# Narrow attention on four 64x64 tiles of TensorE: scores, masks and maxima as quarter products, with half-swapped mask copies

## The chip, the cores and the metric

The kernel runs on one core of one Trainium2 chip (trn2). The metric is the device time of one execution in microseconds (us). A measurement of this kernel before gave 1554.16 us as the median of three executions, from 1553.24 to 1557.32.

## What is computed

Eight samples of 256 tokens with 128 channels pass through four layers. Each layer adds a gated cross attention to a context of 512 tokens and then a gated feed-forward part. The change touches the attention of the third and the fourth layer ("layer two" and "layer three", counted from 0), which have 16 heads of 8 channels. Layer two adds a bias by position and a mask given by the input, and its softmax has a sink of 1; layer three has a triangular mask and a padding mask:

```python
# layer two
scores = jnp.einsum('bhqd,bhkd->bhqk', Q, K) * scale + bias
scores = jnp.where(mask[:, None, :, :] == 0, -jnp.inf, scores)
m = jnp.max(scores, axis=-1, keepdims=True)
e = jnp.exp(scores - m)
out = jnp.einsum('bhqk,bhkd->bhqd', e / (1.0 + jnp.sum(e, axis=-1, keepdims=True)), V)
# layer three
energy = jnp.where(padding_mask[:, None, None, :] & tri_mask[None, None, :, :],
                   jnp.einsum('bhse,bhke->bhsk', qh, kh) * scale, neg)
out = jnp.einsum('bhsk,bhke->bhse', jax.nn.softmax(energy, axis=-1), vh)
```

## The kernel before

The program is a sequence of phases. `narrow_attention` (L1540) is one of them and is built twice, for layer two (about 815 to 1065 us) and layer three (about 1255 to 1530 us). Each phase gives every engine its own list of instructions; the engines meet only at semaphores, so the order in which an engine's list is written is the order in which it works.

Queries, keys and biases are cut into bf16 parts and stacked as rows of the operands `q_op` and `k_op`: up to 60 rows for one head. Two heads sit side by side, head j = 0 on partitions 0 to 63 and j = 1 on partitions 64 to 127 (`GROUP_ROWS` is 64). A product of one head therefore uses one row half of the 128x128 array with all 128 columns, and two products on different row halves can run at the same time.

The work goes in steps of which a sample has 16 (`step`, L1811). TensorE's part of a step has four pieces, and the two kinds of them belong to different samples, since the maxima of a sample run 13 steps (`LAG`) ahead of its scores:

- `score` (L1777): for two heads and two blocks of 128 keys, four products of 256 columns into the bank pair `psE[s % 2]`, head j in its own bank. Keys are the output partitions. The row maximum is subtracted by three more rows of the operands. It waits until ScalarE has read this bank pair two steps earlier (`exped`).
- `mask` (L1791): adds the mask to the scores in the bank, as a product of the identity with `maddT`, the mask with keys on partitions. As a product on one row half sees only 64 keys, each head needs one product on either half, of 512 columns each. A step has four: first (head 0, half 0) and (head 1, half 1), and after the maxima (head 1, half 0) and (head 0, half 1), behind a wait on `half_masked`, so that two row halves never write the same bank at a time. The last one releases ScalarE (`scored`).
- `maximum` (L1762): for two heads, one product each of 128 queries with 512 keys into `psM[j]`. It waits until VectorE has read the bank in the step before (`max_read`).
- `weigh` (L1797): four products of f32 on four column strips of 32 (each runs as two passes), which weigh the values with the exponentials of four heads of an earlier quad.

VectorE reads both `psM` banks in each step, adds the mask with queries on partitions (`madd`) and takes the row maximum (L1978). Twice per sample it splits the turned maxima into bf16 parts, which SP and POOL copy into `q_op` by DMA (L1638); once per sample it normalises and adds the result. ScalarE takes the exponential of a whole bank pair (L1921, 128 x 1024). POOL makes `madd` and `maddT` of a sample (L1694). SP's queue holds, per sample, the loads of masks, keys and query rows and the maxima rows, with waits between them (L1676). At some steps TensorE also turns maxima, turns outputs, projects, and makes the values of the next sample. In the first 13 steps of a layer there are no scores and masks yet, and in its last 13 steps there are no maxima any more.

Of the kernel before, what the change touches and what calls it, by code (L numbers as in the profile page):

```python
# [13 lines left out]
P = 128  # L14
# [1525 lines left out]
def narrow_attention(nc, io, res, cfg):  # L1540
# [9 lines left out]
    with Phase(nc, cfg.name) as ph:  # L1550
# [10 lines left out]
        maddT = [ph.sb(f"maddT{i}", [P, KT, S], BF16) for i in range(RING)]  # L1561
        mx = [ph.sb(f"mx{i}", [P, HEADS * QT]) for i in range(RING)]
# [28 lines left out]
        masked, half_masked = ph.sem("masked"), ph.sem("half_masked")  # L1591
# [49 lines left out]
        with ph.block() as block:  # L1641
            @block.sync
            def _(sp):
# [17 lines left out]

                def maxima(v, r, half):
                    sp.wait_ge(max_split, (2 * v + half + 1) * n_split)
                    maxima_rows(sp, r, half, 0, max_in)
# [7 lines left out]
                for j in range(2):  # L1672
                    load_queries(1, 1, j)
                maxima(0, 0, 0)
                maxima(0, 0, 1)
                for v in range(2, B):  # L1676
# [6 lines left out]
                    load_queries(v, r, 1)  # L1683
                    maxima(v - 1, (r - 1) % RING, 1)
# [43 lines left out]
            def _(pe):  # L1728
# [33 lines left out]
                def maximum(v, r, s, j, first):  # L1762

                    n = QT * s + j
                    if not (first and n < 2):
                        pe.wait_ge(max_read, v * HEADS * QT + n - 1)
                    group = slice(j * GROUP_ROWS, j * GROUP_ROWS + rows)
                    pe.matmul(psM[j][:], q_op[r][group, s // 2, s % 2 * P:(s % 2 + 1) * P], k_op[r][group, s // 2, :],  # L1768
                              start=True, stop=True).then_inc(max_scored, 1)
# [7 lines left out]
                def score(w, r, s, first):  # L1777
# [6 lines left out]
                    for k in range(2):  # L1784
                        at = (s % 2 * 2 + k) * P
                        for j in range(2):
                            group = slice(j * GROUP_ROWS, j * GROUP_ROWS + rows + 3)
                            pe.matmul(psE[s % 2][:, j, k, :], k_op[r][group, s // 2, at:at + P], q_op[r][group, s // 2, :],  # L1788
                                      start=(k == 0), stop=False, skip_group_check=True)

                def mask(r, s, j, row_group, last):  # L1791

                    group = slice(row_group * GROUP_ROWS, (row_group + 1) * GROUP_ROWS)
                    return pe.matmul(psE[s % 2][:, j, :, :], res.identb[group, :], maddT[r][group, s % 2 * 2:s % 2 * 2 + 2, :],  # L1794
                                     start=False, stop=last, skip_group_check=True)
# [15 lines left out]
                def step(v, r, turn, inner=False):  # L1811
# [7 lines left out]
                    for s in range(HEADS if take_max else LAG):  # L1819
# [3 lines left out]
                        if take_exp:  # L1823
                            if es == 0:
                                pe.wait_ge(masked, 2 * (w + 1))
                            score(w, at, es, first)
                            mask(at, es, 0, 0, False)
                            mask(at, es, 1, 1, False).then_inc(half_masked, 1)
# [3 lines left out]
                        if take_exp:  # L1832
                            pe.wait_ge(half_masked, w * HEADS + es + 1)
# [1111 lines left out]
```

## Time and profile before

| | us |
|---|---|
| median of three executions | 1554.16 |
| profiled execution, its own time | 1553.39 |
| its span, from the first to the last instruction | 1551.4 |
| TensorE busy with products | 1375.9 |
| VectorE busy | 1052.1 |
| ScalarE busy | 796.0 |
| POOL busy | 678.7 |

The granted clock of TensorE was 0.923 of full speed over the whole span. Products are pipelined: a group of products that start together lasts longer than the time until the next group starts, so the starts, not the lengths, tell what a product costs. In a row of the timeline, xN means N instructions of one kind taken together, the duration runs from the first start to the last end, and brackets give the idle time of that engine just before and what ended it. Weight loads stand apart from the products (PEld) and overlap them. Idle time of an engine that doesn't set the end costs nothing.

### The profile page before, as it was taken

The numbers are of one execution on the slowest core, as the hardware profiler recorded it, in microseconds if no ns is written. First come the engines' busy times: TensorE is split into PE (matmuls) and PEld (weight loads), VectorE is DVE, ScalarE is ACT, GpSimd is POOL, SyncE is SP. The second block draws the span as 40 slices with busy tenths as digits, with TensorE's granted clock in tenths as the row PEclk, the third lists the DMA queues.
The fourth block names the chain that finished last, engine by engine and source line by source line (L and its number), as shares of the span: only waits on it lengthen the run. The fifth ranks groups of instructions, "written<-read, shape, count | busy, mean of one in ns | idle before, by whom it ended". The sixth has DMA issues, their size and how long they took to land. (4 is left out here: it accounts for less than half of the span.)

```text
span 1551.4 us, 29898 instructions
## 1 busy us (share of the span) xinstructions
PE 1375.9 (89%) x10332; PEld 739.9 (48%) x10332; DVE 1052.1 (68%) x3269; ACT 796.0 (51%) x1144; POOL 678.7 (44%) x542
## 2 busy tenths in 40 slices
PE   6999968658999999999648999999899769999995
PEld 4444454525666666666422333333577613333332
DVE  4988844166676667666478777774566788787766
ACT  2777723336565666654243555556443216555553
POOL 4776613514676667667432422320310073543300
PEclk8999978958999999999776999999899869999997
DMA  4556644535431444220134533420400032322200
GB/s 147 192 223 225 232 143 162 158 118 221 153 138 55 150 150 157 65 107 1 24 80 97 95 79 71 96 45 2 89 13 1 1 55 40 65 47 45 40 6 28
DMA packets 90456, 147.89 MB, mean 95 GB/s; under 512 B 18305, under 2 KB 63516, under 8 KB 86727
## 3 DMA queue, kind: packets, MB, share of 16 engines
q1 hardware_dynamic: 82752, 116.50, 26.5%
q10 hardware_dynamic: 2688, 25.56, 4.3%
q0 software_dynamic: 4880, 4.04, 1.3%
q8 instruction: 82, 1.34, 0.4%
q14 instruction: 54, 0.44, 0.1%
HBM read 93.66 MB, written 45.11 MB: 89 GB/s over the span
## 5 line engine op out<-in xcount | busy, mean ns | idle before, releaser
L1978 DVE CUSTOM_DVE_ANT_0 a_junk<-a_psM,a_madd 128x512 bf16<-128x512 f32 x512 | 332.0, 683 | 83.6 <-issue 81.1
L1921 ACT ACTIVATE a_probs<-a_psE 128x1024 f32<-128x1024 f32 x256 | 262.0, 1023 | 197.1 <-PE a_psE L1794 197.0
L2387 DVE TENSOR_REDUCE a_mx<-a_psM 128x1 f32<-128x512 f32 x236 | 148.1, 668 | 124.4 <-PE a_psM L2211 124.4
L1794 PE MATMUL a_psE<-a_maddT,res_identb 64*128 64x512 bf16 x1024 | 223.5, 386 | 1.7
L1768 PE MATMUL a_psM<-narrow_k_op,narrow_q_op 57*128 57x512 bf16 (+1 forms) x512 | 151.4, 408 | 28.0 <-DVE a_mx L1978 16.7
L2348 ACT ACTIVATE a_probs<-a_psE 128x1024 f32<-128x1024 f32 x128 | 130.8, 1024 | 85.8 <-PE a_psE L2233 82.5
L1638 POOL DMA_DIRECT2D narrow_q_op<-a_max_parts x96 | 50.3, 529 | 279.1 <-DVE a_max_parts L1991 279.0
L2181 POOL TENSOR_TENSOR a_half_sum<-a_probs 128x1024 f32<-128x1024 f32 x64 | 150.8, 2356 | 32.6 <-ACT a_probs L2348 32.6
L1805 PE MATMUL a_psO<-a_probs,narrow_values 128*32 128x256 f32 x2048 | 162.8, 392 | 1.1 <-ACT a_probs L1921 1.1
L2229 PE MATMUL a_psE<-a_qT,a_kT 64*128 64x256 f32 x1024 | 133.9, 381 | 0.0
L2245 PE MATMUL a_psO<-a_probs,a_values 128*64 128x256 f32 x1024 | 124.6, 385 | 0.8 <-ACT a_o_raw L2332 0.8
L2369 DVE RECIPROCAL a_o_raw<-a_o_raw 128x256 f32<-128x256 f32 x64 | 111.4, 1741 | 11.0 <-ACT a_o_raw L2332 11.0
L2229 PEld LDWEIGHTS a_psE<-a_qT,a_kT 64*128 64x128 f32 x1024 | 98.9, 190 | 19.7 <-issue 2.4
L1788 PE MATMUL a_psE<-narrow_q_op,narrow_k_op 60*128 60x256 bf16 (+1 forms) x1024 | 103.0, 277 | 1.0 <-DMA narrow_q_op<-a_max_parts 0.9
L204 POOL TENSOR_SCALAR res_xn<-res_X,res_mv,n_rstd 128x128 f32<-128x128 f32 x20 | 17.2, 868 | 189.4 <-DVE n_rstd L190 189.4
L1300 DVE SCALAR_TENSOR_TENSOR res_X<-f2e_psY,f_combine,res_X 128x128 f32<-128x128 f32 x256 | 71.6, 344 | 37.6 <-PE f2e_psY L1238 37.6
L2168 POOL TENSOR_TENSOR a_OT<-a_o_raw 128x256 f32<-128x256 f32 x64 | 46.6, 729 | 104.9 <-DVE a_o_raw L2369 104.9
L2245 PEld LDWEIGHTS a_psO<-a_probs,a_values 128*64 128x64 f32 x1024 | 68.0, 136 | 51.1 <-issue 20.6
L1768 PEld LDWEIGHTS a_psM<-narrow_k_op,narrow_q_op 57*128 57x128 bf16 (+1 forms) x512 | 41.1, 96 | 106.9 <-DVE a_mx L1978 88.2
L2185 POOL TENSOR_TENSOR a_key_sum<-a_half_sum 128x512 f32<-128x512 f32 x64 | 81.2, 1268 | 9.0
L1805 PEld LDWEIGHTS a_psO<-a_probs,narrow_values 128*32 128x32 f32 x2048 | 41.0, 108 | 80.1 <-issue 76.3
L1238 PEld LDWEIGHTS f2e_psY<-f_w,f2e_hT 128*128 128x128 f32 x512 | 65.6, 191 | 26.0 <-issue 25.2
(379 smaller groups left out, 2518.4 us busy)
## 6 DMA issues: line engine op xcount, KB each, us to landing
wide_k<-a_k_stage SPq DMA_DIRECT2D x32, 512.0 KB, 2.6
a_k_part<-wide_k SPq DMA_DIRECT2D x64, 256.0 KB, 3.4
wide_v<-a_v_stage SPq DMA_DIRECT2D x24, 512.0 KB
a_kT<-wide_k ACTq DMA_DIRECT2D x6, 2048.0 KB
a_values<-wide_v ACTq DMA_DIRECT2D x6, 2048.0 KB, 8.9
keys<-a_parts SPq DMA_DIRECT2D x96, 64.0 KB, 1.9
narrow_k_op<-keys SPq DMA_DIRECT2D x30, 192.0 KB
narrow_q_op<-a_y_parts SPq DMA_DIRECT2D x180, 32.0 KB
```

Source lines behind the costliest of these rows:

```text
L1768: pe.matmul(psM[j][:], q_op[r][group, s // 2, s % 2 * P:(s % 2 + 1) * P], k_op[r][group, s // 2, :], start=True, stop=True).then_inc(max_s ...
L1788: pe.matmul(psE[s % 2][:, j, k, :], k_op[r][group, s // 2, at:at + P], q_op[r][group, s // 2, :], start=(k == 0), stop=False, skip_group_c ...
L1794: return pe.matmul(psE[s % 2][:, j, :, :], res.identb[group, :], maddT[r][group, s % 2 * 2:s % 2 * 2 + 2, :], start=False, stop=last, skip ...
L1805: last = pe.matmul(psO[32 * j:32 * j + 32, g, :], values[r][:, t, h, :], probs[:, h % (2 * QUAD), t, :], start=(s == 0 and t == 0), stop=( ...
L1921: act.activation(probs[:, head:head + 2, k:k + 2, :], psE[es % 2][:], ACT.Exp).then_inc(exped, 1)
L1978: dve.tensor_tensor_reduce(junk[j][:], psM[j][:], madd[r][:, t, :], 1.0, -3.0e38, ALU.add, ALU.max, mx[r][:, max_place(h, t):max_place(h, ...
L2181: pool.tensor_tensor(half_sum[:], probs[p % 2][:, :, 0:2, :], probs[p % 2][:, :, 2:4, :], ALU.add).then_inc(halved, 1)
L2229: pe.matmul(psE[half][:, j, k, :], kT[r][group, p, at:at + P], qT[r][group, p, :], start=(k == 0), stop=False, skip_group_check=True)
L2245: pe.matmul(psO[j * WIDE_E:(j + 1) * WIDE_E, 0, :], values[r][:, k, at:at + WIDE_E], probs[p % 2][:, j, k, :], start=(k == 0), stop=False, ...
L2348: act.activation(probs[p % 2][:, :, 2 * half:2 * half + 2, :], psE[half][:], ACT.Exp).then_inc(exped, 1)
L2369: dve.reciprocal(o_raw[p % 2][:, 1, :], o_raw[p % 2][:, 1, :]).then_inc(inverted, 1)
L2387: dve.tensor_reduce(mx[r][:, at:at + 1], max_bank(2 * p + t, j, first), AX.X, ALU.max).then_inc(max_read, 1)
```

## The change

Every product of scores, masks and maxima is split by output columns into two halves of 64, each with a tile position of its own, so that a row half and a column half make four quarters of the array. A step has eight score products of 256 columns, four mask products of 512 and four maximum products of 512. For the masks, head j stays on row half j for both halves of the keys: the identity's 64x64 block is loaded, and the 64 keys that lie on the other partition half come from `maddT_cross`, a copy of `maddT` with its partition halves swapped. SP makes this copy for each sample by two DMAs of 128 KB, behind a wait on `masked`; TensorE waits on `crossed` where it waited on `masked`. The order in a step becomes scores, masks, maxima, weighing; the wait on `half_masked` goes.

```diff
--- before.py
+++ after.py
@@ -1559,6 +1559,7 @@
         cT = [ph.sb(f"cT{i}", [P, S2]) for i in range(RING)]
         madd = [ph.sb(f"madd{i}", [P, QT, S2], BF16) for i in range(RING)]
         maddT = [ph.sb(f"maddT{i}", [P, KT, S], BF16) for i in range(RING)]
+        maddT_cross = [ph.sb(f"maddT_cross{i}", [P, KT, S], BF16) for i in range(RING)]
         mx = [ph.sb(f"mx{i}", [P, HEADS * QT]) for i in range(RING)]
         max_rest = ph.sb("max_rest", [HALF * QT, P])
         max_parts = [ph.sb(f"max_parts{i}", [HALF * QT, 3, P], BF16) for i in range(2)]
@@ -1588,7 +1589,7 @@
         query_made, bias_scaled, bias_made, row_done = (ph.sem(n) for n in ("query_made", "bias_scaled", "bias_made", "row_done"))
         mask_in = [ph.sem(f"mask_in{i}") for i in range(RING)]
         loaded = [ph.sem(f"loaded{i}") for i in range(RING)]
-        masked, half_masked = ph.sem("masked"), ph.sem("half_masked")
+        masked, crossed = ph.sem("masked"), [ph.sem(f"crossed{i}") for i in range(RING)]
         max_scored, max_read = ph.sem("max_scored"), ph.sem("max_read")
         max_turned, max_split = ph.sem("max_turned"), ph.sem("max_split")
         max_in, max_in_other = ([ph.sem(f"{n}{i}") for i in range(2)] for n in ("max_in", "max_in_other"))
@@ -1659,6 +1660,13 @@
                     sp.wait_ge(split, 4 * (u // 2) + 4)
                     query_rows(sp, u, r, j)
 
+                def cross_masks(u, r):
+
+                    sp.wait_ge(masked, 2 * (u + 1))
+                    for j in range(2):
+                        sp.dma_start(maddT_cross[r][(1 - j) * GROUP_ROWS:(2 - j) * GROUP_ROWS],
+                                     maddT[r][j * GROUP_ROWS:(j + 1) * GROUP_ROWS]).then_inc(crossed[r], 16)
+
                 def maxima(v, r, half):
                     sp.wait_ge(max_split, (2 * v + half + 1) * n_split)
                     maxima_rows(sp, r, half, 0, max_in)
@@ -1671,6 +1679,8 @@
                 load_keys(1, 1)
                 for j in range(2):
                     load_queries(1, 1, j)
+                for u in range(2):
+                    cross_masks(u, u)
                 maxima(0, 0, 0)
                 maxima(0, 0, 1)
                 for v in range(2, B):
@@ -1681,6 +1691,7 @@
                     load_queries(v, r, 0)
                     maxima(v - 1, (r - 1) % RING, 0)
                     load_queries(v, r, 1)
+                    cross_masks(v, r)
                     maxima(v - 1, (r - 1) % RING, 1)
                 maxima(B - 1, (B - 1) % RING, 0)
                 maxima(B - 1, (B - 1) % RING, 1)
@@ -1765,8 +1776,11 @@
                     if not (first and n < 2):
                         pe.wait_ge(max_read, v * HEADS * QT + n - 1)
                     group = slice(j * GROUP_ROWS, j * GROUP_ROWS + rows)
-                    pe.matmul(psM[j][:], q_op[r][group, s // 2, s % 2 * P:(s % 2 + 1) * P], k_op[r][group, s // 2, :],
-                              start=True, stop=True).then_inc(max_scored, 1)
+                    n = GROUP_ROWS
+                    for c in range(2):
+                        last = pe.matmul(psM[j][c * n:(c + 1) * n, :], q_op[r][group, s // 2, s % 2 * P + c * n:s % 2 * P + (c + 1) * n], k_op[r][group, s // 2, :],
+                                         start=True, stop=True, tile_position=(j * n, c * n))
+                    last.then_inc(max_scored, 1)
 
                 def turn_maxima(v, r, half):
                     if cfg.q_bias and r == 0 and half == 0:
@@ -1783,16 +1797,22 @@
                         pe.wait_ge(exped, w * HEADS + s - 1)
                     for k in range(2):
                         at = (s % 2 * 2 + k) * P
-                        for j in range(2):
-                            group = slice(j * GROUP_ROWS, j * GROUP_ROWS + rows + 3)
-                            pe.matmul(psE[s % 2][:, j, k, :], k_op[r][group, s // 2, at:at + P], q_op[r][group, s // 2, :],
-                                      start=(k == 0), stop=False, skip_group_check=True)
-
-                def mask(r, s, j, row_group, last):
-
-                    group = slice(row_group * GROUP_ROWS, (row_group + 1) * GROUP_ROWS)
-                    return pe.matmul(psE[s % 2][:, j, :, :], res.identb[group, :], maddT[r][group, s % 2 * 2:s % 2 * 2 + 2, :],
-                                     start=False, stop=last, skip_group_check=True)
+                        for j, c in ((0, 0), (0, 1), (1, 0), (1, 1)):
+                            n = GROUP_ROWS
+                            group = slice(j * n, j * n + rows + 3)
+                            pe.matmul(psE[s % 2][c * n:(c + 1) * n, j, k, :], k_op[r][group, s // 2, at + c * n:at + (c + 1) * n], q_op[r][group, s // 2, :],
+                                      start=(k == 0), stop=False, tile_position=(j * n, c * n), skip_group_check=True)
+
+                def mask(r, s):
+
+                    n = GROUP_ROWS
+                    for j in range(2):
+                        group = slice(j * n, (j + 1) * n)
+                        for c in range(2):
+                            keys = maddT[r] if c == j else maddT_cross[r]
+                            last = pe.matmul(psE[s % 2][c * n:(c + 1) * n, j, :, :], res.identb[group, group], keys[group, s % 2 * 2:s % 2 * 2 + 2, :],
+                                             start=False, stop=True, tile_position=(j * n, c * n), skip_group_check=True)
+                    last.then_inc(scored, 1)
 
                 def weigh(w, r, quad, t, first):
                     if t == 0:
@@ -1822,17 +1842,12 @@
                         first = not inner and v == (0 if s >= LAG else 1)
                         if take_exp:
                             if es == 0:
-                                pe.wait_ge(masked, 2 * (w + 1))
+                                pe.wait_ge(crossed[at], 32 * (w // RING + 1))
                             score(w, at, es, first)
-                            mask(at, es, 0, 0, False)
-                            mask(at, es, 1, 1, False).then_inc(half_masked, 1)
+                            mask(at, es)
                         if take_max:
                             for j in range(2):
                                 maximum(v, r, s, j, not inner and v == 0)
-                        if take_exp:
-                            pe.wait_ge(half_masked, w * HEADS + es + 1)
-                            mask(at, es, 1, 0, True)
-                            mask(at, es, 0, 1, True).then_inc(scored, 1)
 
                         quad, t = es // QUAD - 1, es % QUAD
                         if quad >= 0 and take_exp:
```

## Rows read from the trace of the kernel before

**Rows 1.** The page, part 1: busy time, share of span, instructions.

```profile
PE 1375.9 (89%) x10332; PEld 739.9 (48%) x10332; DVE 1052.1 (68%) x3269; ACT 796.0 (51%) x1144; POOL 678.7 (44%) x542
```

**Rows 2.** Windows: busy us of PE, PEld, DVE, ACT, POOL; clock; DMA.

```profile
900.00:960.00 60.00, 58.46 (x594) 22.66 (x594) 47.05 (x211) 34.26 (x40) 20.78 (x16) 1.00 0.43 90
...
1380.00:1440.00 60.00, 57.85 (x590) 22.08 (x584) 44.98 (x203) 33.68 (x38) 23.74 (x22) 1.00 0.29 51
```

**Rows 3.** Timeline of PE from 900.9 us: start, duration, product.

```profile
900.61 0.40 PE L1805 MATMUL a_psO<-a_probs,narrow_values 128*32 128x256 f32 x4
900.94 0.39 PE L1788 MATMUL a_psE<-narrow_q_op,narrow_k_op 60*128 60x256 bf16 x4
...
901.39 0.61 PE L1768 MATMUL a_psM<-narrow_k_op,narrow_q_op 57*128 57x512 bf16 x2
...
902.15 0.64 PE L1805 MATMUL a_psO<-a_probs,narrow_values 128*32 128x256 f32 x8
902.72 0.39 PE L1788 MATMUL a_psE<-narrow_q_op,narrow_k_op 60*128 60x256 bf16 x4
902.95 0.38 PE L1794 MATMUL a_psE<-a_maddT,res_identb 64*128 64x512 bf16 x2
903.17 0.40 PE L1768 MATMUL a_psM<-narrow_k_op,narrow_q_op 57*128 57x512 bf16 x2
903.39 0.39 PE L1794 MATMUL a_psE<-a_maddT,res_identb 64*128 64x512 bf16 x2
903.71 0.64 PE L1805 MATMUL a_psO<-a_probs,narrow_values 128*32 128x256 f32 x8
904.28 0.28 PE L1775 MATMUL a_psX<-res_ident,a_mx 128*16 128x128 f32 x1
```

**Rows 4.** Timeline of DVE, same stretch.

```profile
901.81 0.69 DVE L1978 CUSTOM_DVE_ANT_0 a_junk<-a_psM,a_madd 128x512 bf16<-128x512 f32 x1 [0.25 <-issue]
...
902.43 0.68 DVE L1978 CUSTOM_DVE_ANT_0 a_junk<-a_psM,a_madd 128x512 bf16<-128x512 f32 x1
...
903.04 0.08 DVE L1978 DVE_READ_ACCUMULATOR2_ANT a_mx<- 128x1 f32 x1
```

**Rows 5.** Waits from 840 to 1040 us: total, times, longest.

```profile
PEld a_psM L1768 <- DVE a_mx L1978: 26.4, 64, 1.5
```

**Rows 6.** Timeline of POOL in layer two.

```profile
906.26 1.54 POOL L1638 DMA_DIRECT2D narrow_q_op<-a_max_parts  x3 [13.41 <-DVE a_max_parts L1991]
...
918.26 3.63 POOL L1702 TENSOR_SCALAR a_maddT<-a_maskT 128x1024 bf16<-128x1024 int32 x1
...
937.57 1.54 POOL L1638 DMA_DIRECT2D narrow_q_op<-a_max_parts  x3 [13.41 <-DVE a_max_parts L1991]
```

**Rows 7.** Timeline of PE at the end of layer three.

```profile
1522.72 1.93 PE L1805 MATMUL a_psO<-a_probs,narrow_values 128*32 128x256 f32 x32 [0.55 <-ACT a_probs L1921]
```

**Rows 8.** Groups by line and form, weight loads: count, busy us, mean ns.

```profile
L2229 PEld LDWEIGHTS a_psE<-a_qT,a_kT 64*128 64x128 f32 x1024 | 98.9, 190 | 19.7 <-issue 2.4
L2245 PEld LDWEIGHTS a_psO<-a_probs,a_values 128*64 128x64 f32 x1024 | 68.0, 136 | 51.1 <-issue 20.6 <-ACT a_probs L2348 3.0
...
L1794 PEld LDWEIGHTS a_psE<-a_maddT,res_identb 64*128 64x128 bf16 x1024 | 51.5, 94 | 48.7 <-PE a_psE L1794 41.3
L1805 PEld LDWEIGHTS a_psO<-a_probs,narrow_values 128*32 128x32 f32 x2048 | 41.0, 108 | 80.1 <-issue 76.3 <-ACT a_probs L1921 2.8
```

**Rows 9.** Timeline of PEld from 471.9 us.

```profile
471.80 1.64 PEld L2258 LDWEIGHTS a_psX<-ahead_wo,a_OT 128*128 128x128 f32 x14
```

**Rows 10.** Timeline of PE in the last steps of layer three.

```profile
1509.15 0.84 PE L1794 MATMUL a_psE<-a_maddT,res_identb 64*128 64x512 bf16 x4
...
1510.72 0.84 PE L1794 MATMUL a_psE<-a_maddT,res_identb 64*128 64x512 bf16 x4
```

**Rows 11.** Timeline of SP's queue in layer two.

```profile
924.75 3.97 SPq L1618 DMA_DIRECT2D narrow_q_op<-a_y_parts  x6
937.31 2.08 SPq L1638 DMA_DIRECT2D narrow_q_op<-a_max_parts  x3
```

## The prediction

> **What bounds the kernel now.** I read the page first: TensorE is the busiest engine, 89% of the span [rows 1]. The change touches only the narrow attention, which is built twice (layer two, about 815 to 1065 us, and layer three, about 1255 to 1530 us), so next come two 60 us stretches of these stages, one of each layer [rows 2]: TensorE is busy 58.46 and 57.85 of 60 us at a granted clock of 1.00, VectorE about 46, ScalarE 34, and DMA stays below half. TensorE is the first suspect, but a busy TensorE can be one that waits between products, so the timeline decides.
>
> The reader should follow one head step in it [rows 3]. From 902.72 to 904.28 a step runs without a wait: scores 0.23 us, first masks 0.22, both maxima 0.22 (they start together), second masks 0.32, and weighing 0.57 until the next start. That is 1.56 us. The 0.32 is 0.22 of products and 0.10 of draining before the tiles change shape. The step before it, from 900.94, took 1.78: its two maxima started at 901.39 and were not done as a pair, because the second had to wait until VectorE had read the same bank. That wait is named in the list of waits: 26.4 us in 64 places in 200 us [rows 5]. Its cause is VectorE's own pace [rows 4]. It begins to read 0.42 us after the product starts (901.39 to 901.81), the second read begins 0.62 later, and its result is written at 903.12 (903.04 and 0.08): 1.73 us after the products. The next second maximum starts at 903.17, that is 1.78 after the first. So two limits alternate: a TensorE step of 1.56 and a VectorE round of 1.78, 3.34 for two. A whole sample takes 31.3 us (906.26 to 937.57) [rows 6]: sixteen steps, the transposes and projections between them, and VectorE's splitting and normalising.
>
> **The masks.** Before, each of the four 512-column mask products of a step has 64 rows and 128 output columns; only two run at a time, as one sits on each row half. After, each of the four has its own 64x64 quarter, so they need 0.22 us in all, not 0.44. The swapped copies make this possible: each row half of the array has to meet the mask of both halves of the keys. Saving: 0.22 us of TensorE per step.
>
> **Scores and maxima.** They become eight and four instructions, from four and two. Each quarter still streams 2 x 256 or 512 columns, the same as a half did, so their time stays 0.23 and 0.22 as long as four quarters run side by side. I see no reason for a gain: no column less is streamed. No row shows a product split both by rows and by columns. The nearest are pairs on two row halves (0.22 for two of 512 columns [rows 3]) and the weighing on four column strips: 32 products of it took 1.93 us, 8 took 0.64 [rows 3, 7], so (1.93 - 0.64) / 6 = 0.215 us for four at once. Both directions overlap alone; I take it that they do together. The other end, two quarters with the same rows one after another, is a rival below.
>
> **More loads.** A step had 8 weight loads for scores, masks and maxima, all of 128 bf16 columns; it will have 16 of 64. A load of 128 bf16 columns takes 94 ns, of 32 f32 columns 108, of 64 f32 columns 136, of 128 f32 columns 190 [rows 8]. So 64 bf16 columns lie between 94 and 136 when seen alone, and what counts is how fast they follow each other: 14 loads of 128 f32 columns took 1.64 us [rows 9], (1.64 - 0.19) / 13 = 0.11 each, or 0.055 for 64 columns; bf16 has half the bytes. In the weighing, loads hide behind the products: the first pass costs 0.64 - 0.40 = 0.24 (0.40 is the length of four that start together, 900.61 [rows 3]), later ones 0.215. I take this: 0.02 us per step, for the first set that nothing covers. Ends: 0, and 16 x 0.055 - 0.67 = 0.21 if all loads go one by one (0.67 is the streaming of scores, masks and maxima after the change).
>
> The row on the loads is peculiar: 128 bf16 columns load faster than 32 f32 ones. The Trainium skill, "TensorEngine Tiling (Array Packing)", Restrictions and Gotchas, says that column tiling turns off the fast weight load, which speaks against this change; the Trainium skill, "TensorE: Matmul & The Clock Gate", LDWEIGHTS (loading the stationary operand), gives columns / 1.2 ns, 53 ns for 64, so 16 loads would be 0.85 us, and in line they would outlast the streaming. The Trainium skill's same page, Part 3, has loads overlap running products only where the row group differs. By that rule of the Trainium skill the weighing's loads, whose strips share all rows, could not hide; the trace has them hidden at 0.215 us a pass.
>
> **The order.** The maxima move behind all the masks. So "scored" comes earlier, and ScalarE (busy 34.26 of 60 us) gets its work sooner; it isn't late anywhere. A maximum that waits now holds up only the weighing and what follows, no longer the second masks of its own step. The wait on half_masked goes too. Where there are no maxima it is visible: in the last 13 steps of a layer the four masks start at 1509.15 and the step takes 1.57 (1509.15 to 1510.72), with all four masks lasting 0.84 [rows 10]; two pairs in a row would need 0.22 + 0.39 = 0.61, so about 0.22 is that wait.
>
> **The copies.** Two DMAs of 128 KB per sample, issued on SP behind the wait for the masks. SP has issued the last query rows of a sample at 928.72 and then idles to 937.31 [rows 11]; the masks of that sample were made by 921.89 [rows 6]. So the new wait finds its masks made and 8.6 us for two issues of about 0.5 us; queued behind it are only the maxima rows of the next half. TensorE needs the copies more than a sample later. At nothing, unless the masks came 7 us later.
>
> **The sum.** TensorE's own step goes from 1.56 to 1.34, with the loads 1.36. VectorE's round stays. Write a pair of steps: products at 0; the first maximum of the next step can go at 1.36, VectorE reads it at 1.78 just after it has finished (1.73); the second goes at 1.78; weighing, scores and masks follow it by 0.32 + 0.57 + 0.45, so the next pair starts at 3.12 to 3.14, in place of 3.34. The pair gains one saving, not two: the other step is VectorE's. A step in which VectorE also splits or normalises is VectorE's as well, so I take 7 of 16 steps as TensorE's. Per layer there are 8 x 16 = 128 steps with maxima, the first 13 without masks: 115 x 7/16 = 50 steps x 0.20 = 10.0 us. The last 13 steps have no VectorE round: 0.22 of products and 0.22 of the wait, less 0.02, is 0.42 x 13 = 5.5 us. Together 15.5 per layer, 31 for both. From the profiled execution's 1553.4 (its span of 1551.4 and 2.0 around it; 0.8 below the median of 1554.2) this gives **1522 us**.
>
> **Rivals.** *Loads in line.* All 16 loads of a step follow each other at 0.055: the step is 1.34 + 0.21 = 1.55, as before. The steps with maxima gain nothing; in the last 13 (12 loads, 0.66 against 0.45 of streaming) 0.44 - 0.21 = 0.23 is left: 2 x 13 x 0.23 = 6 us, 1547. For it: twice the loads, and not of the quick kind. Against: the weighing hides its own. The rules of the Trainium skill on loads, cited above, would give the same.
>
> *Quarters that share rows take turns.* Then scores 0.46, masks 0.44, maxima 0.44, drain 0.10, weighing 0.57: 2.01 us, longer than VectorE's round, in each of 115 steps against a mean of 1.67; 0.34 x 115 = 39 per layer, the last 13 steps as before: 1553 + 78 = 1631, slower. It decides from the point where a step passes 1.67, that is 0.33 above 1.34. For it: no row shows a quarter. Against: strips with the same rows do overlap [rows 7]. The Trainium skill, "TensorE: Matmul & The Clock Gate", Part 3, lists 16 tiles split both ways at 10.6 times; no run here shows it.
>
> *VectorE follows.* If its round shrank with TensorE's step, all 115 steps would gain 0.20: 2 x (23 + 5.5) = 57, 1496. Against: its reads are back to back at 0.62 with a fixed 0.42 ahead of them [rows 4].
>
> **Chances.** Forecast 0.72 (its own range 1514 to 1535, from 5 to 9 of 16 steps and loads of 0 to 0.08); loads in line 0.12; taking turns 0.11; VectorE follows 0.05. What a measurement of this kernel tells from no change is about 0.3%, 4.7 us: faster is below 1549.5. Loads in line lies near that bound, 0.07 of it faster and 0.05 the same. Faster 0.84, same 0.05, slower 0.11. The range leaves out taking turns and VectorE's following: 1512 to 1550.
>
> **What would show it.** Right: four masks that start within some 0.03 us and are followed 0.32 later by weighing; a head step of 1.34 to 1.36 beside one of 1.78; the wait of the maxima on VectorE longer than 26.4 us per 200; last steps of 1.12 to 1.15; a sample of about 29.9 us. Wrong: score pairs 0.2 us apart (turns), gaps between masks and maxima with loads in them (loads in line), a granted clock under 1.00 where waiting has grown, or a wait on the crossed copies.

## The result, and the profile after

The changed kernel takes 1527.5 us (median of eight, 1522.3 to 1531.8) where the kernel before took 1553.7 on the same chip: a ratio of 0.983, 95% interval 0.981 to 0.985 (one further execution, outside these eight, took 1537.4). That is 26 us less; the forecast was 31 less, 1522. The profiled execution took 1527.0 us, its span is 1525.2 and the granted clock over the span 0.917 (before 0.923).

The busy times of the page stand against [rows 1], the windows of the same two stretches against [rows 2] (columns as there; the last window is used further down).

```profile
PE 1341.1 (88%) x11868; PEld 745.1 (49%) x11868; DVE 1051.3 (69%) x3269; ACT 796.6 (52%) x1144; POOL 679.5 (45%) x542
```

```profile
900.00:960.00 60.00, 55.28 (x796) 22.82 (x794) 47.74 (x219) 35.60 (x40) 20.87 (x16) 1.00 0.48 100
1380.00:1440.00 60.00, 56.36 (x792) 23.12 (x784) 47.68 (x217) 35.32 (x40) 25.61 (x26) 0.97 0.34 60
862.00:870.00 8.00, 5.46 (x71) 1.84 (x71) 3.33 (x17) 3.42 (x5) 0.00 (x0) 0.79 0.28 66
```

VectorE, ScalarE and POOL do the same work as before, TensorE is busy 35 us less. It stays the busiest engine, but in 60 us of layer two it is now idle for 4.7 us, three times as long as before.

The timeline of PE in layer three, two steps without a transpose or projection between them; it answers to [rows 3].

```profile
1352.13 0.41 PE L1803 MATMUL a_psE<-narrow_q_op,narrow_k_op 51*64 51x256 bf16 x8
1352.38 0.38 PE L1813 MATMUL a_psE<-a_maddT,res_identb 64*64 64x512 bf16 x1
1352.38 0.38 PE L1813 MATMUL a_psE<-a_maddT_cross,res_identb 64*64 64x512 bf16 x2
1352.38 0.38 PE L1813 MATMUL a_psE<-a_maddT,res_identb 64*64 64x512 bf16 x1
1352.60 0.39 PE L1781 MATMUL a_psM<-narrow_k_op,narrow_q_op 48*64 48x512 bf16 x4
1352.91 0.64 PE L1825 MATMUL a_psO<-a_probs,narrow_values 128*32 128x256 f32 x8
1353.48 0.41 PE L1803 MATMUL a_psE<-narrow_q_op,narrow_k_op 51*64 51x256 bf16 x8
...
1353.94 0.85 PE L1781 MATMUL a_psM<-narrow_k_op,narrow_q_op 48*64 48x512 bf16 x4
1354.73 0.64 PE L1825 MATMUL a_psO<-a_probs,narrow_values 128*32 128x256 f32 x8
1355.30 0.41 PE L1803 MATMUL a_psE<-narrow_q_op,narrow_k_op 51*64 51x256 bf16 x8
```

The four masks start together at 1352.38 and the maxima follow 0.22 later, so four quarters run side by side. TensorE's step is 1.35 us (1352.13 to 1353.48), where it was 1.56. The next one is 1.82: its four maxima are not done together (0.85 long, followed by the weighing 0.79 after their start, not 0.31), as VectorE has not read the second bank. The pair takes 3.17, where it took 3.34.

Where the time went is read from first and last starts of the maximum's products, in a view by line: count, shortest/median/longest ns, first and last start, form. First before, then after; in each the first line is layer two, the second layer three.

```profile
L1768 PE MATMUL a_psM<-narrow_k_op,narrow_q_op x256: 376/377/631, 816.5 to 1059.4; 57*128 57x512 bf16 x128
L1768 PE MATMUL a_psM<-narrow_k_op,narrow_q_op x256: 376/377/631, 1257.9 to 1498.8; 48*128 48x512 bf16 x128
```

```profile
L1781 PE MATMUL a_psM<-narrow_k_op,narrow_q_op x512: 376/377/633, 814.3 to 1052.9; 57*64 57x512 bf16 x171
L1781 PE MATMUL a_psM<-narrow_k_op,narrow_q_op x512: 376/377/633, 1246.5 to 1477.5; 48*64 48x512 bf16 x171
```

Layer three's stretch goes from 240.9 to 231.0 us (9.9 less; forecast 10.0), layer two's from 242.9 to 238.6 (4.3 less; forecast 10.0). From the last maximum to the last weighing it is 20.1 where it was 25.5, 5.4 less in either layer (forecast 5.5). So what is missing, 5.7 us, lies in one place: the steps with maxima of layer two. The list of waits from 840 to 1040 us (total, times, longest) says what came in:

```profile
PEld a_psM L1781 <- DVE a_mx L1993: 34.5, 70, 1.5
PE a_psE L1803 <- DMA narrow_q_op<-a_max_parts: 5.1, 3, 2.5
```

The wait on VectorE has grown from 26.4 [rows 5], as foretold. The second line is new in size. In the same list of the kernel before it was 0.9 us in one place:

```profile
PE a_psE L1788 <- DMA narrow_q_op<-a_max_parts: 0.9, 1, 0.9
```

TensorE's first scores of a half sample wait for the maxima rows that SP and POOL copy into `q_op`. The three waits, and what one does to the products behind it, in the timeline of PE (brackets: idle time and what ended it):

```profile
865.94 0.41 PE L1803 MATMUL a_psE<-narrow_q_op,narrow_k_op 60*64 60x256 bf16 x8 [2.54 <-DMA narrow_q_op<-a_max_parts]
...
867.76 0.64 PE L1803 MATMUL a_psE<-narrow_q_op,narrow_k_op 60*64 60x256 bf16 x8
868.19 0.63 PE L1813 MATMUL a_psE<-a_maddT,res_identb 64*64 64x512 bf16 x1
...
926.04 0.41 PE L1803 MATMUL a_psE<-narrow_q_op,narrow_k_op 60*64 60x256 bf16 x8 [0.62 <-DMA narrow_q_op<-a_max_parts]
...
956.95 0.41 PE L1803 MATMUL a_psE<-narrow_q_op,narrow_k_op 60*64 60x256 bf16 x8 [1.97 <-DMA narrow_q_op<-a_max_parts]
```

After the idle 2.54 us the scores take 0.43 (867.76 to 868.19) instead of 0.24: the granted clock from 862 to 870 us is 0.79 (the last of the windows above), where it was 1.00 before, so for part of this stretch TensorE runs at its lower level of 1.2 GHz. The queue of SP and the instructions of POOL show why the rows come late:

```profile
919.39 2.06 SPq L1639 DMA_DIRECT2D narrow_q_op<-a_max_parts  x3
```

```profile
946.08 3.63 POOL L1712 TENSOR_SCALAR a_madd<-a_mask 128x1024 bf16<-128x1024 int32 x1 [10.41 <-DMA a_maskT<-in_maskT]
949.79 3.63 POOL L1713 TENSOR_SCALAR a_maddT<-a_maskT 128x1024 bf16<-128x1024 int32 x1
953.48 1.61 POOL L1639 DMA_DIRECT2D narrow_q_op<-a_max_parts  x3
```

At 919.37 VectorE has split the maxima, SP issues its rows to 921.45, and the first score can start at 926.04, 4.6 us after that. In the kernel before the same rows were used like this:

```profile
922.30 2.08 SPq L1638 DMA_DIRECT2D narrow_q_op<-a_max_parts  x3
```

```profile
929.02 0.40 PE L1788 MATMUL a_psE<-narrow_q_op,narrow_k_op 60*128 60x256 bf16 x4
```

They were issued from 922.30 to 924.38 and used at 929.02, also 4.6 us after the issue, but with a wait too short for the list (0.1 us): the cover from the split (922.27) was 6.75 us, now it would be 6.05 (919.37 to 925.42). The semaphore events of the two traces, which mark each landing, have the last rows down at 928.9 before and at 925.8 after. At 953.48 there is a second cause: POOL first makes the masks, and issues its rows 4.5 us after SP did (948.96). The scores start 1.9 us after POOL's last issue (955.09 to 956.95), and by the semaphore events SP's rows were down at 955.1 and POOL's at 956.7, so this wait is mostly POOL's. The longest wait, half of the 5.1 us, is of the first kind: SP issued these rows by 859.0, and they and POOL's landed at 865.5 and 865.7, 6.5 us after SP's last issue.

### The profile page after: what moved, and what is told of

It reads as the page before. It is cut to its first block and busy times, and to the rows that moved or that the text cites. A ratio compares the mean times of both kernels' runs of the same rounds, so it can differ in the third digit from the quotient of the medians.

```text
span 1525.2 us, 33002 instructions
## 1 busy us (share of the span) xinstructions
PE 1341.1 (88%) x11868; PEld 745.1 (49%) x11868; DVE 1051.3 (69%) x3269; ACT 796.6 (52%) x1144; POOL 679.5 (45%) x542
## 5 line engine op out<-in xcount | busy, mean ns | idle before, releaser
L1781 PE MATMUL a_psM<-narrow_k_op,narrow_q_op 57*64 57x512 bf16 (+1 forms) x1024 | 168.2, 419 | 33.5 <-DVE a_mx L1993 21.5
L1803 PE MATMUL a_psE<-narrow_q_op,narrow_k_op 60*64 60x256 bf16 (+1 forms) x2048 | 110.2, 287 | 5.5 <-DMA narrow_q_op<-a_max_parts 5.4
L1781 PEld LDWEIGHTS a_psM<-narrow_k_op,narrow_q_op 57*64 57x64 bf16 (+1 forms) x1024 | 49.2, 108 | 121.0 <-DVE a_mx L1993 107.0
L1813 PE MATMUL a_psE<-a_maddT,res_identb 64*64 64x512 bf16 x512 | 104.0, 388 | 0.0
L1813 PE MATMUL a_psE<-a_maddT_cross,res_identb 64*64 64x512 bf16 x512 | 102.0, 388 | 0.0
L1803 PEld LDWEIGHTS a_psE<-narrow_q_op,narrow_k_op 60*64 60x64 bf16 (+1 forms) x2048 | 38.9, 106 | 86.8 <-issue 70.4
```

What stands on the lines that cost most here:

```text
L1781: last = pe.matmul(psM[j][c * n:(c + 1) * n, :], q_op[r][group, s // 2, s % 2 * P + c * n:s % 2 * P + (c + 1) * n], k_op[r][group, s // 2, :],
L1803: pe.matmul(psE[s % 2][c * n:(c + 1) * n, j, k, :], k_op[r][group, s // 2, at + c * n:at + (c + 1) * n], q_op[r][group, s // 2, :], start= ...
L1813: last = pe.matmul(psE[s % 2][c * n:(c + 1) * n, j, :, :], res.identb[group, group], keys[group, s % 2 * 2:s % 2 * 2 + 2, :], start=False, ...
```

## The experiments

Ratios are to the kernel before on the same chip, with 95% intervals. "Stretch" is first to last maximum as above, from the profiled execution.

**The masks alone.** Scores and maxima stay whole, on the changed kernel:

```diff
-    for c in range(2):
-        last = pe.matmul(psM[j][c * n:(c + 1) * n, :], ..., tile_position=(j * n, c * n))
+    pe.matmul(psM[j][:], q_op[r][group, s // 2, s % 2 * P:(s % 2 + 1) * P], k_op[r][group, s // 2, :], ...)
...
-        for j, c in ((0, 0), (0, 1), (1, 0), (1, 1)):
-            pe.matmul(psE[s % 2][c * n:(c + 1) * n, j, k, :], ..., tile_position=(j * n, c * n), ...)
+        for j in range(2):
+            pe.matmul(psE[s % 2][:, j, k, :], k_op[r][group, s // 2, at:at + P], q_op[r][group, s // 2, :], ...)
```

> Only the masks stay on four quarters; scores and maxima go back to halves of 64 rows by 128 columns. Theory (a change of tile shape drains the array, 0.10 us each as before weighing): two more changes in a step, scores to masks and masks to maxima, so TensorE's step is 1.34 + 0.20 = 1.54 us, as long as the 1.56 of the kernel before; the steps with maxima gain next to nothing, the last 13 steps of a layer keep 0.35 each, 9 us in all: about 1544 (1538 to 1550). Rival (halves and quarters mix without a drain, and fewer loads are better): the step is 1.34 to 1.36, about 1525.

Measured: 1549.7 us, ratio 0.999 (0.996 to 1.001). Timeline of PE, one step in layer three:

```profile
1361.35 0.39 PE L1799 MATMUL a_psE<-narrow_q_op,narrow_k_op 51*128 51x256 bf16 x4
1361.67 0.40 PE L1809 MATMUL a_psE<-a_maddT,res_identb 64*64 64x512 bf16 x1
...
1362.01 0.39 PE L1779 MATMUL a_psM<-narrow_k_op,narrow_q_op 48*128 48x512 bf16 x2
...
1362.90 0.39 PE L1799 MATMUL a_psE<-narrow_q_op,narrow_k_op 51*128 51x256 bf16 x4
```

From scores to masks it takes 0.32, from masks to maxima 0.34, where neighbours of one shape take 0.23 and 0.22: each change of tile shape costs about 0.10. The step is 1.55, as before. So the eight scores and four maxima gain nothing themselves; they are there so that the shape stays the same from the scores to the maxima, and without them nearly all is lost. The Trainium skill, "TensorEngine Tiling (Array Packing)", Key Properties, says that a change of tiling mode drains TensorE; the trace agrees, with 0.10 us.

**The order alone,** on the kernel before: the maxima go behind both mask pairs, and the wait on `half_masked`, which stays, now stands between the pairs with nothing to cover it.

```diff
-                        if take_max:
-                            for j in range(2):
-                                maximum(v, r, s, j, not inner and v == 0)
...
+                        if take_max:
+                            for j in range(2):
+                                maximum(v, r, s, j, not inner and v == 0)
```

> The kernel before with nothing but the new order: scores, all four masks, maxima, weighing; halves as before, with the wait on half_masked between the mask pairs. Theory (the order is no gain by itself; the saving is in the quarter masks): that wait is no longer covered by the maxima, 0.22 us, so TensorE's step is 1.56 + 0.22 = 1.78, equal to VectorE's round, against a mean of 1.67 before: 0.11 x 115 = 13 us per layer at most, about 1570 (1558 to 1582). Rival (the gain comes from giving ScalarE its scores ahead of the maxima): 1530 to 1550, and no wait of ScalarE that grows.

Measured: 1574.0 us, ratio 1.012 (1.009 to 1.016). Timeline of PE in layer three:

```profile
1380.99 0.39 PE L1788 MATMUL a_psE<-narrow_q_op,narrow_k_op 51*128 51x256 bf16 x4
1381.22 0.83 PE L1794 MATMUL a_psE<-a_maddT,res_identb 64*128 64x512 bf16 x4
1381.89 0.38 PE L1768 MATMUL a_psM<-narrow_k_op,narrow_q_op 48*128 48x512 bf16 x2
...
1382.78 0.39 PE L1788 MATMUL a_psE<-narrow_q_op,narrow_k_op 51*128 51x256 bf16 x4
```

The masks take 0.67 (1381.22 to 1381.89): 0.44 of products and 0.23 of the wait that [rows 10] showed. The step is 1.79 without any help of VectorE. In this kernel the order is only good with quarters.

**The old order with quarters,** on the changed kernel: scores, maxima, masks.

```diff
                             score(w, at, es, first)
-                            mask(at, es)
                         if take_max:
                             for j in range(2):
                                 maximum(v, r, s, j, not inner and v == 0)
+                        if take_exp:
+                            mask(at, es)
```

> The changed kernel with the maxima between scores and masks, all still on quarters. Theory (VectorE's round decides in half of the steps, ScalarE is never late): TensorE's step stays 1.36; a maximum that waits for VectorE now also holds up the masks, which costs ScalarE's slack only: 1526 to 1532, no more than 0.4% from the changed kernel. Rival (the place of the maxima matters, as ScalarE gets its work later): 1540 or more, with the wait of scores on ScalarE above 4.5 us per 200.

Measured: 1532.4 us, ratio 0.987 (0.985 to 0.989), 5 to 6 us above the changed kernel, at the upper end of what was expected. Layer three's stretch is 235.3 (1249.3 to 1484.6), 4.3 more. In the timeline of PE a late maximum now holds up the masks of its own step:

```profile
1362.14 0.41 PE L1803 MATMUL a_psE<-narrow_q_op,narrow_k_op 51*64 51x256 bf16 x8
1362.38 0.86 PE L1781 MATMUL a_psM<-narrow_k_op,narrow_q_op 48*64 48x512 bf16 x4
1362.84 0.40 PE L1813 MATMUL a_psE<-a_maddT,res_identb 64*64 64x512 bf16 x1
...
1363.08 0.38 PE L1813 MATMUL a_psE<-a_maddT,res_identb 64*64 64x512 bf16 x1
```

The pair is 3.16 here too (1360.79 to 1363.95), so clean steps (those with nothing but the four pieces) don't pay for the order. The rest would lie in steps with other work in them, which was not taken apart.

**Is VectorE's round the limit?** In both kernels VectorE reads half of each bank in layer three, which shortens its round while TensorE's work stays the same:

```diff
-  t = s % 2
+  t, cut = s % 2, S if cfg.q_bias else 0
...
-  dve.tensor_tensor_reduce(junk[j][:], psM[j][:], madd[r][:, t, :], ...
+  dve.tensor_tensor_reduce(junk[j][:, cut:S2], psM[j][:, cut:S2], madd[r][:, t, cut:S2], ...
```

> The kernel before, with VectorE reading 256 of the 512 keys of each maximum in layer three (the keys that layer three's masks can allow lie in the second half of the 512; layer two is left alone). Theory (two limits alternate, TensorE's step of 1.56 us and VectorE's round of 1.78): the round falls to about 1.2, so every step of layer three is TensorE's; its stretch from the first to the last maximum, 240.9 us, loses 0.11 x 115 = 13 us and a few of VectorE's splitting: 222 to 230; whole kernel about 1538. Rival (VectorE is not a limit): below 4 us.

> The changed kernel with the same cut of VectorE's reads in layer three. Theory: with the round out of the way the change saves 0.20 to 0.22 us in every step, 23 to 25 us from the first to the last maximum of layer three, against 9.9 as it is: 199 to 206 us beside 222 to 230 of the kernel before with the same cut; whole kernel about 1501. Rival (loads or TensorE's own limits hold the quarters back, not VectorE): the difference of the two cut kernels in this stretch stays near 10 us.

Measured: 1527.1 us, ratio 0.982 (0.979 to 0.986), for the kernel before, and 1494.3, ratio 0.961 (0.958 to 0.965), for the changed one. Layer three's stretch in the first and in the second:

```profile
L1768 PE MATMUL a_psM<-narrow_k_op,narrow_q_op x256: 376/376/631, 1253.3 to 1471.3; 48*128 48x512 bf16 x128
```

```profile
L1781 PE MATMUL a_psM<-narrow_k_op,narrow_q_op x512: 376/376/633, 1245.8 to 1444.2; 48*64 48x512 bf16 x171
```

That is 218.0 and 198.4: with a short round the change is worth 19.6 us in this stretch, with the full round 9.9. VectorE's round takes half of TensorE's saving. 218.0 lies below what was expected: before the change VectorE already cost 22.9 us here, not 13. In the second kernel layer two, whose code is that of the changed kernel, has a stretch of 244.3 and waits of 8.2 us for maxima rows in 840 to 1040. So this wait differs from one execution to the next, and a single profile of layer two is good to some 6 us only (238.6 and 244.3 for the same code; 242.9 and 243.8 for that of the kernel before). The 5.7 us that layer two fell short by are no larger than that. That the rows cost them has to come from the runs below.

**Do POOL's masks make the rows late?** The loads of a sample's masks go one sample ahead (the first line stands ahead of the loop), so that POOL has made the masks long before:

```diff
+                load_masks(2, 2)
...
-                    load_masks(v, r)
+                    if v + 1 < B:
+                        load_masks(v + 1, (v + 1) % RING)
```

> The changed kernel, with layer two's masks loaded one sample earlier in SP's queue, so that POOL makes them right after the second half of maxima rows and not while the first half of the next is due. Theory (layer two fell short by some 5 us because its first scores wait for maxima rows that POOL issues only after its masks): the wait of scores on the DMA of maxima rows, 5.1 us in 200, goes to below 1, layer two takes 4 to 6 us less: 1522 (1520 to 1524). Rival (the rows come late for another reason, such as the copies in SP's queue, or layer two is slower by its clock): 1526 to 1529, waits as they were.

Measured: 1527.2 us, ratio 0.983 (0.981 to 0.985): no gain, the expectation missed. POOL's and PE's timeline:

```profile
919.93 1.60 POOL L1639 DMA_DIRECT2D narrow_q_op<-a_max_parts  x3 [6.15 <-DVE a_max_parts L2008]
```

```profile
926.60 0.41 PE L1805 MATMUL a_psE<-narrow_q_op,narrow_k_op 60*64 60x256 bf16 x8 [0.91 <-DMA narrow_q_op<-a_max_parts]
```

POOL now idles and issues its rows with the split, yet the scores still start 4.9 us after SP's last issue (921.73). Five waits from 820 to 960 us add up to 5.5, where the changed kernel's four add up to 5.4; in 840 to 1040, the stretch of the expectation, 3.5 us are left of 5.1. The wait that was POOL's went from 1.97 to 0.81, but another grew from 0.26 to 2.05, so POOL was one part, and not what set the time. The other theory is that the rows stand behind the loads of masks, keys, positions and query rows, which the DMA engines are still moving.

**Take the mask loads out of that stretch.** They are issued behind the copies, after the second maxima rows of a sample, not between the first and the second:

```diff
                 maxima(0, 0, 0)
+                load_masks(2, 2)
                 maxima(0, 0, 1)
...
-                    load_masks(v, r)
...
                     cross_masks(v, r)
+                    if v + 1 < B:
+                        load_masks(v + 1, (v + 1) % RING)
```

> The changed kernel, with layer two's masks again loaded one sample ahead, but placed in SP's queue behind the first half of maxima rows and the mask copies, where the queue's transfers have run out, and no longer ahead of the keys. Theory (with the masks loaded early POOL was on time, yet the maxima rows still landed 4.4 to 4.9 us after their issue, because 1 MB of masks and the sample's other loads were queued on the DMA engines ahead of them): the rows land within 2 us or so, the wait of scores on them goes from 5.1 us per 200 to below 1, layer two's stretch from the first to the last maximum from 238.6 us to 232 to 235; whole kernel about 1521. Rival (the small rows are slow whatever is queued): waits as they were, 1527.

Measured: 1520.3 us, ratio 0.979 (0.976 to 0.982), about 7 us below the changed kernel by the ratios. The list of waits holds no wait of the scores on these rows any more. In the DMA view, 905 to 930 us in 40 slices, each digit is the busy share of the DMA engines in tenths; first the changed kernel, then this one:

```profile
DMA  0000899999929799992865565632232122118920
```

```profile
DMA  5789696464556423110001122228749999400000
```

The changed kernel issues its rows at 919.39 (24th digit), into engines busy for 5 to 6 tenths; this one does so into nearly idle ones, as its SP and PE timelines show:

```profile
914.62 2.06 SPq L1639 DMA_DIRECT2D narrow_q_op<-a_max_parts  x3
```

```profile
920.58 0.41 PE L1805 MATMUL a_psE<-narrow_q_op,narrow_k_op 60*64 60x256 bf16 x8
```

These are the first scores that need the rows, two steps behind the making of the values. They come 3.9 us after the last issue (916.68) and don't wait. By the semaphore events the rows were down at 917.9, 1.3 us after the last issue, where the changed kernel's took 4.2 to 4.3. Layer two's stretch is 233.4 (813.1 to 1046.5), 9.5 less than before: by this profile the forecast's 10.0 is there as soon as this wait is gone, and the times, whose intervals hardly meet, agree with about 7 of it. The mask copies are in SP's queue in the changed kernel and in this one, so they are not what made the rows late.

The packets in the traces show the order in which they moved. The six query loads issued just ahead of the rows are 384 packets of 512 bytes, SP's rows 24 of 256. In the changed kernel the query loads' packets start from 918.9 to 923.5 and the rows' from 921.1 to 924.0, among the last of them and behind. With the mask loads moved, the query loads' have all started by 916.0 and the rows' run from 916.0 to 917.4. So the rows stood behind query loads that were late themselves: from their first issue to their first packet it took 6.8 us (from 912.17) against 4.8 here (from 906.52). The Trainium skill, "DMA: Bandwidth & Descriptors", Queues, rings and completion order, says that each DMA engine takes a queue's descriptors in the order of the ring. That fits SP's rows. POOL's rows, on a queue of their own, moved as late (921.2 to 924.0), so the order in one queue is not the whole of it; on which engines they stood was not measured.

**Spread the maxima,** against VectorE's round. The first maximum goes ahead of the scores, the second behind the masks, and the pieces of the two heads alternate so that both row halves stay busy:

```diff
+  score_waits(w, es, first)
+  maximum(v, r, s, 0, first_max)
+  score_half(at, es, 1, 0)
+  score_half(at, es, 1, 1)
+  score_half(at, es, 0, 0)
+  mask_half(at, es, 1)
+  score_half(at, es, 0, 1)
+  mask_half(at, es, 0).then_inc(scored, 1)
+  maximum(v, r, s, 1, first_max)
```

> The changed kernel with the two row halves of the array out of step: half 0 does its maximum, scores, masks; half 1 its scores, masks, maximum. Each half streams as many columns as before, but the two maxima come 0.43 us apart, so VectorE reads the first while the second is made. Theory (VectorE's round is 0.42 of delay and two reads; spread out, the delay is covered and 1.24 is left, below TensorE's 1.36): the steps with maxima become TensorE's, 1.36 to 1.45 each; 0.2 x 57 = 11 us per layer less, about 1505 (1500 to 1515). Rival (a product that waits for its row half holds up those of the other half, as they go out in order): 1527 or more.

Measured: 1509.8 us, ratio 0.972 (0.967 to 0.977). Layer three's stretch is 218.5 (1237.4 to 1455.9), 12.5 less than in the changed kernel.

The same with the masks one sample ahead:

> Both, staggered halves and masks loaded one sample earlier in layer two. Theory (the two are apart: the faster the steps, the more layer two's first scores wait for POOL's maxima rows): 5 to 8 us below the staggered kernel alone, about 1498. Rival: the same as the staggered kernel.

Measured: 1503.4 us, ratio 0.966 (0.963 to 0.970). By the medians it is 6.4 below the run above, but the intervals overlap and two of the four executions above took 1504.3 and 1504.9, so the gain isn't clear of noise. 11.4 us of waits for the rows remain in 840 to 1040; they now stand ahead of the first maximum.

**Both together:** spread maxima, and the masks loaded after the second maxima rows.

> The staggered halves with that placing of the mask loads. Theory: layer two comes as near to layer three's 218.5 us from the first to the last maximum as the changed kernel does, 220 to 224 against 235.7; whole kernel about 1494 to 1498. Rival (a faster step leaves too little time for the rows, however empty the queue): 1503 or more, as with the masks early.

Measured: 1494.9 us (1491.2 to 1497.2), ratio 0.963 (0.960 to 0.965), below both kernels, and as fast as the changed kernel with VectorE reading half of each bank (1494.3). Timelines of PE and of DVE in layer three:

```profile
1305.37 0.40 PE L1783 MATMUL a_psM<-narrow_k_op,narrow_q_op 48*64 48x512 bf16 x2
...
1305.84 0.38 PE L1783 MATMUL a_psM<-narrow_k_op,narrow_q_op 48*64 48x512 bf16 x2
...
1306.72 0.40 PE L1783 MATMUL a_psM<-narrow_k_op,narrow_q_op 48*64 48x512 bf16 x2
```

```profile
1305.83 0.69 DVE L2032 CUSTOM_DVE_ANT_0 a_junk<-a_psM,a_madd 128x512 bf16<-128x512 f32 x1
...
1306.45 0.69 DVE L2032 CUSTOM_DVE_ANT_0 a_junk<-a_psM,a_madd 128x512 bf16<-128x512 f32 x1
...
1307.18 0.69 DVE L2032 CUSTOM_DVE_ANT_0 a_junk<-a_psM,a_madd 128x512 bf16<-128x512 f32 x1
```

A clean step is now TensorE's own, 1.35 (1305.37 to 1306.72), with no 1.82 between. VectorE needs 1.24 for two reads and starts the next pair 1.35 after the last: as one bank is filled while it reads the other, the 0.42 ahead of a read no longer stands in each round. The stretches are 221.3 (814.1 to 1035.4) and 219.1 (1229.0 to 1448.1). Over the three runs with spread maxima layer three stays at 218.5, 218.9 and 219.1, while layer two goes from 235.7 over 231.9 (masks early) to 221.3 with the mask loads out of the way: the rows' wait shows here more clearly than above. But 219.1 is still 20.7 more than the 198.4 with VectorE reading half, so spreading the maxima doesn't take out all that VectorE's reads cost. It also has a price: the waits of the scores now stand ahead of the first maximum, and from 1245 to 1440 us loads for maxima wait 20.1 us for ScalarE, in 24 places.

## Why the prediction was right, and where it was off

- **Quarters side by side, masks 0.22 less: right.** The masks start within 0.01 us and take 0.22. Turns among quarters that share rows (1631) would have shown score pairs 0.2 apart; there are none.
- **Loads at 0.02 per step: right.** A load of 64 bf16 columns takes 106 to 110 ns, longer than the 94 to 96 of 128 columns [rows 8], and a step has 16 of them, yet scores take 0.245 instead of 0.23 and the step is 1.35. In the timeline of PEld the four mask loads lie side by side from 1352.27 to 1352.39, while the scores on the same quarters run to 1352.54. The Trainium skill, "TensorE: Matmul & The Clock Gate", Part 3, has loads overlap running products only where the row group differs; here the measurement decides against it, since loads for quarters of one row group stay hidden.
- **A pair of 3.12 to 3.14: nearly.** It is 3.17. Seven of 16 steps at 0.20 came to 10.0, and layer three lost 9.9, but the factors were off the other way round: with VectorE's round shortened the 115 steps gain 0.17 each (19.6 / 115), and about half of that, not 7/16, is left with the full round (9.9 of 19.6). That 10.0 and 9.9 agree so well is luck: a saving that was too large met a share that was too small.
- **The last steps: right.** They take 1.13, forecast 1.12 to 1.15, as the timeline of PE at the end of layer three shows (it answers to [rows 10]):

```profile
1486.76 0.41 PE L1803 MATMUL a_psE<-narrow_q_op,narrow_k_op 51*64 51x256 bf16 x8
...
1487.89 0.71 PE L1770 MATMUL a_psX<-narrow_wo,a_AT 128*128 128x128 f32 x4
```

- **The copies at nothing: right.** SP issues them at 926.15 for 1.41 us (0.7 each, not 0.5) and then idles to 933.86; no product waits on them.
- **The step that failed: the 10.0 us of the steps with maxima, taken alike for both layers.** Layer two got 4.3 of them. The prediction followed what the new copies queue behind on SP, but not the chain that was there already: VectorE's split, the rows' issue on SP and POOL, their landing, the first scores of a half. Its cover shrinks with TensorE's steps. The kernel before showed it at its edge, with 0.9 us of wait in 200 and 6.75 us from split to use, of which 2.1 are issue and 4.6 landing. With 6.05 us left it shows: 5.1 us of waits in 200, and a lower clock behind the longest. A granted clock under 1.00 where waiting has grown was one of the prediction's own signs of being wrong. (It shows in layer three too, 0.97 from 1380 to 1440 behind a wait of 1.5 us on VectorE, where the sum held all the same.) Taking the mask loads away from it brought layer two to 9.5 of 10.0. The total was still near because the other terms held, and by luck: layer two began 2.2 us earlier (814.3, not 816.5), and this start lies anywhere from 808.5 to 815.1 in the other runs, on either kernel.
- **The rival "VectorE follows" (1496)** was dismissed as VectorE's reads were back to back with a fixed 0.42 ahead. That holds for this order of the products. Spreading the maxima takes the 0.42 out, and with the rows in time the kernel comes to 1494.9. So a part of it was a limit of the order and not of VectorE: of the 32.6 us that VectorE's half reads take off layer three's stretch (231.0 to 198.4), the order alone takes 11.9 (231.0 to 219.1).

## What to carry to other kernels

When the busiest engine gets faster, look at every transfer that it nearly waits for: a wait of 0.9 us in the trace before marks a chain that has no slack left, and its price comes with the change. Cut products into quarters together with their neighbours, since each change of tile shape costs 0.10 us and eats the gain of the one piece. Where two engines hand two buffers to and fro, fill them apart in time, and the fixed delay ahead of each read lies beside the other read.

## What was not expected of the hardware

A load of 64 bf16 columns onto a quarter takes longer (106 to 110 ns) than one of 128 onto a row half (94 to 96). Rows of 2 KB, issued 3 us behind the last query load, landed 4.2 us after SP's last issue, with the DMA engines busy for only 5 to 6 tenths at the issue and 1 to 3 tenths thereafter; with these at 0 to 3 tenths and the query loads through, 1.3 us were enough. A low busy share of the DMA engines did not mean that a small transfer got through.
